# A graph network on one core: the last 68 edge tiles gathered as plain rows while the relation table is made

## The edit

Three parts.

1. The normed rows go, part by part, to a new table `h_table` in memory. GpSimd gathers the source rows of the last 68 tiles from it, before the wait for `rel_table`, and only then the other 1496 tiles from `rel_table`. The 68 raw tiles are converted one every four steps, in steps 16 to 287: TensorE transposes a tile and multiplies it by all 16 matrices (two matmuls of 512 columns), VectorE multiplies the two banks by a mask of the edge's kind and sums over the 16. Steps reach a raw tile through a second table of places (`at2`). Seventeen of the loop's bodies are written out instead of looped.
2. The norm is in eight parts with five square-root calls instead of nine; VectorE evicts nothing until the norm is done. ScalarE evicts all four banks of the first 19 pairs; of the other 30 it evicts two banks and VectorE two.
3. In the attention layers TensorE signals after each two of a step's four sums, and VectorE's additions wait for the half that they read.

```diff
-REL_ENDS = [2, 7, 14, 22, 30, 37, 43, 47, 49]
+REL_ENDS = [3, 10, 18, 26, 34, 41, 46, 49]
+ROOTS = {0: [0], 2: [1, 2], 4: [3, 4], 6: [5, 6], 7: [7]}
+EARLY = {3: 1, 4: 2, 5: 3, 6: 4, 7: 4, 8: 3, 9: 2}
+ALONE = sum(EARLY.values())
+RAW = 68
...
@@ attention_layers, TensorE
-                        last.then_inc(s_ready, 1)
+                            if s % 2 == 1:
+                                last.then_inc(s_ready, 1)
@@ attention_layers, VectorE
+                        if s % 2 == 0:
+                            dve.wait_ge(s_ready, 2 * (g - ADD) + (1 + s // 2))
                         if s == 0:
-                            dve.wait_ge(s_ready, g - (ADD - 1))
...
@@ relations, GpSimd
+            for c in range(REL_PARTS):
+                w = nodes_of(c)
+                pool.wait_ge(node_done, c + 1)
+                pool.dma_start(h_table[w.start * P:w.stop * P, :].rearrange("(w p) f -> p w f", p=P), hv[:, w, :]).then_inc(h_stored, 16)
+            pool.wait_ge(zero_row, 32)
+            pool.wait_ge(h_stored, 16 * REL_PARTS)
+
+            for i in range(RAW):
+                nc.gpsimd.indirect_dma_start(
+                    raw[:, i, :], None, h_table,
+                    bass.IndirectOffsetOnAxis(ap=e["index"][:, NEAR * GROUP + i:NEAR * GROUP + i + 1], axis=0)).then_inc(raw_gathered, 16)
...
-            for q in range(TILE_GROUPS):
+            for q in range(NEAR):
...
+            pool.wait_ge(raw_ready, RAW)
+            pool.sem_inc(landed, RAW_GROUPS)
@@ relations, TensorE
+            def turn_raw(r):
+
+                pe.wait_ge(hT_ready, TURNED + PAIRS + r)
+                nc.tensor.transpose(ps_raw, raw[:, r, :], k["ident"][:, :]).then_inc(hT_ps, 1)
+
+            def project_raw(r):
+
+                pe.wait_ge(hT_ready, TURNED + PAIRS + r + 1)
+                if r >= 1:
+                    pe.wait_ge(raw_ready, r)
+                for n in range(2):
+                    nc.tensor.matmul(banks[5 + n][:, :], raw_T, wrel[0:D, n * 8:n * 8 + 8, :].rearrange("p r f -> p (r f)"),
+                                     start=True, stop=True).then_inc(prod_ps[0], 1)
...
+            for n in range(1, PICKS + 1):
+                for i in range(RING):
+                    if i % 4 == 0:
+                        turn_raw(n * 4 - 4 + i // 4)
+                    if i % 4 == 1:
+                        project_raw(n * 4 - 4 + i // 4)
+                    tiles(n, i, False)
@@ relations, VectorE
+            for j in range(ALONE, PAIRS):
+                evict(j)
...
+            def pick(r):
+
+                for n in range(2):
+                    dve.wait_ge(prod_ps[0], (PAIRS + r) * 2 + n + 1)
+                    mask = chosen[:, r, n * 8:n * 8 + 8].unsqueeze(2).to_broadcast([P, RELS // 2, D])
+                    nc.vector.tensor_tensor(picked[:, n * 8:n * 8 + 8, :], banks[5 + n][:, :].rearrange("p (r f) -> p r f", f=D), mask,
+                                            ALU.mult).then_inc(prod_dve, 1)
+                dve.wait_ge(prod_dve, (PAIRS - ALONE + r) * 2 + 2)
+                nc.vector.tensor_reduce(raw[:, r, :],
+                                        picked.rearrange("p r f -> p f r"), AX_X, ALU.add).then_inc(raw_ready, 1)
```

More of the change, by code:

```diff
@@ L41 @@
 FIN = 2 + 3 * PARTS
-REL_ENDS = [2, 7, 14, 22, 30, 37, 43, 47, 49]
+REL_ENDS = [3, 10, 18, 26, 34, 41, 46, 49]
[3 more added lines that the diff above has]
+RAW = 68
+RAW_GROUPS = RAW // GROUP
+RAW_AT = (WINDOWS * HF - RING * GROUP * P) // D
+NEAR = TILE_GROUPS - RAW_GROUPS
 REL_PARTS = len(REL_ENDS)
@@ L391, in slot_edges @@
         need_row = sb("need_row", [J, P], I32)
+        far = sb("far", [J, P], I32)
+        shift = sb("shift", [J, P], I32)
         reach = sb("reach", [P, 4])
@@ L510, in _ @@
             nc.vector.tensor_scalar(need_row[:, :], need_row[:, :], 1, None, ALU.add).then_inc(tabs_ready, 1)
+            nc.vector.tensor_scalar(far[:, :], run_row[:, :], NEAR * GROUP, None, ALU.is_ge).then_inc(tabs_ready, 1)
+            nc.vector.tensor_scalar(shift[:, :], run_row[:, :], RAW_AT - NEAR * GROUP, None, ALU.add).then_inc(tabs_ready, 1)
+            dve.wait_ge(tabs_ready, 13)
+            nc.vector.tensor_tensor(shift[:, :], shift[:, :], at_row[:, :], ALU.subtract).then_inc(tabs_ready, 1)
+            dve.wait_ge(tabs_ready, 14)
+            nc.vector.tensor_tensor(shift[:, :], shift[:, :], far[:, :], ALU.mult).then_inc(tabs_ready, 1)
+            dve.wait_ge(tabs_ready, 15)
+            nc.vector.tensor_tensor(shift[:, :], shift[:, :], at_row[:, :], ALU.add).then_inc(tabs_ready, 1)
             for r in range(ROUNDS):
@@ L623, in _ @@
             sp.dma_start(d["done"].rearrange("(j e) -> j e", j=4), done_i[:, :]).then_inc(tabs_stored, 16)
-            sp.wait_ge(tabs_stored, 64)
+            sp.wait_ge(tabs_ready, 16)
+            sp.dma_start(d["at2"].rearrange("(j e) -> j e", j=J), shift[:, :]).then_inc(tabs_stored, 16)
+            sp.wait_ge(tabs_stored, 80)
             for name in ("wtab", "at", "need", "done"):
@@ L1111, in step @@
                         if later(n, i, MESSAGE + 2):
-                            act.wait_ge(s_ready, g - MESSAGE - 1)
+                            act.wait_ge(s_ready, 2 * (g - MESSAGE - 1))
                         nc.scalar.activation(msg[:, j % 2, :, :, D],
@@ L1242, in one_hots @@
                     if later(n, i, RING):
-                        dve.wait_ge(s_ready, l * STEPS + n * RING + (i - (RING - 1)))
+                        dve.wait_ge(s_ready, 2 * (l * STEPS + n * RING + (i - (RING - 1))))
                     j = i % RING
@@ L1436, in _, with normed @@
             layer(LAYERS - 1)
-def normed(nc, dve, v, sq, stat, eps_var, std, done, earlier):
+def normed(nc, dve, v, sq, stat, eps_var, std, done, earlier, roots):
     wide = [P, WINDOWS, D]
@@ L1452, in normed @@
     nc.vector.tensor_scalar(stat[:, 1, :], stat[:, 1, :], 1.0 / D, 1e-5, ALU.mult, ALU.add).then_inc(eps_var, 1)
-    dve.wait_ge(std, earlier + 1)
+    dve.wait_ge(std, roots + 1)
     nc.vector.reciprocal(stat[:, 1, :], stat[:, 1, :]).then_inc(done, 1)
@@ L1475, in _ @@
             dve.wait_ge(done, REL_PARTS + 1)
-            normed(nc, dve, v, sq[:, :, :], stat, var_ready, std_ready, done, REL_PARTS)
+            normed(nc, dve, v, sq[:, :, :], stat, var_ready, std_ready, done, REL_PARTS, len(ROOTS))
         @block.scalar
@@ L1488, in _, with relations @@
             sp.wait_ge(stored, 16 * len(parts))
-def relations(nc, k, e, d, t, x, Wrel, rel_table):
+def relations(nc, k, e, d, t, x, Wrel, rel_table, h_table):
     with ExitStack() as ctx:
@@ L1501, in relations @@
         PAIRS = WINDOWS // 2
-        LOW, HOT, RAWS = WINDOWS * HF, RING * GROUP * P, RING * GROUP * D
-        assert HOT + RAWS <= LOW and REL_ENDS[-1] == PAIRS
-        h, acc, banks, index = t["h"], t["acc"], t["banks"], e["index"]
+        LOW, HOT = WINDOWS * HF, RING * GROUP * P
+        PICKS = RAW // 4
+        assert HOT + RING * GROUP * D <= LOW and (LOW - HOT) % D == 0 and RAW <= WINDOWS
+        assert REL_ENDS[-1] == PAIRS and RAW % 4 == 0 and PICKS + 1 < BODIES
+        h, acc, banks = t["h"], t["acc"], t["banks"]
         wrel = sb("wrel", [P, RELS, D])
@@ L1507, in relations @@
         hT = sb("hT_r", [P, 2, P])
+        codes = sb("codes_r", [P, SLOTS], I32)
         room = sb("room", [P, LOW + WINDOWS * D])
@@ L1511, in relations @@
         hot = room[:, 0:HOT].rearrange("p (i s f) -> p i s f", i=RING, s=GROUP)
-        rows = room[:, HOT:HOT + RAWS].rearrange("p (a f) -> p a f", f=D)
+        rows = room[:, HOT:HOT + (RAW_AT + RAW) * D].rearrange("p (a f) -> p a f", f=D)
+        raw = room[:, LOW:LOW + RAW * D].rearrange("p (a f) -> p a f", f=D)
         prod = sb("prod", [P, 2, 2, RELS * D])
@@ L1516, in relations @@
         var = sb("var_r", [P, WINDOWS])
+        rel_i = sb("rel_i", [P, RAW], I32)
+        rel_f = sb("rel_f", [P, RAW])
         ps_hT = [banks[i][:, 0:P] for i in range(2)]
         ps_s = [banks[i][:, 0:GROUP * D].rearrange("p (s f) -> p s f", s=GROUP) for i in range(4)]
+        ps_raw = banks[4][0:D, 0:P]
+        raw_T = hT[0:D, 0, :]
+        picked = prod[:, 0, 0, :].rearrange("p (r f) -> p r f", f=D)
+        chosen = prod[:, 1, :, :].rearrange("p b f -> p (b f)")[:, 0:RAW * RELS].rearrange("p (a r) -> p a r", r=RELS)
         av = acc[:, 0:WINDOWS * HEADS * (D + 1)].rearrange("p (w h f) -> p w h f", w=WINDOWS, h=HEADS)
@@ L1531, in relations @@
         prod_first, prod_act, prod_dve = sem("prod_first"), sem("prod_act"), sem("prod_dve")
+        h_stored, raw_gathered, raw_ready = sem("h_stored"), sem("raw_gathered"), sem("raw_ready")
         gathered, landed = t["gathered"], t["landed"]
@@ L1543, in nodes_of, with second_out @@
             return slice(2 * pairs_of(c)[0], 2 * REL_ENDS[c])
[L1545 to L1549, removed]
+        def second_out(eng, j, n):
+            if j < ALONE:
+                eng.wait_ge(prod_act, j * 2 + n + 1)
+            else:
```

(105 more changed lines are left out.)

7 lines of the change are left out of this document (4 added, 3 removed).

## The computation

```python
x = _layernorm(x + attention_layers(x, src, dst, W, b, attn, Wr))    # three layers, two heads
h = x[src]                                                           # 200,000 rows of 64
m = 0
for r in range(16):
    m = m + where(edge_type == r, 1.0, 0.0)[:, None] * (h @ weight[r])
x = _layernorm(x + segment_sum(m, dst, 12500))
```

## Baseline

| what | value |
|---|---|
| median of three runs | 8675.19 us (8673.29 to 8677.07) |
| the profiled execution | 8675.55 us, span 8673.7 us |
| last addition of layer three, end | about 6434 us |
| VectorE's own work for the norm, 6430 to 6660 us, rows of that stretch summed | about 107 us |
| VectorE's evictions in that stretch | 33.8 us busy, 74.6 us idle before them |
| granted clock of TensorE while the relation rows are gathered | 0.50 |
| GpSimd's indirect DMAs, layers and relations | 4692 and 1564 |

### One profiled run, no edit

One profiled execution on the slowest core, in us unless ns is written; L12 is line 12 of the kernel. 1 busy time (PEld: TensorE's weight loads), 2 busy tenths in 40 slices (PEclk: granted clock), 3 DMA queues, 4 the chain that ended last, 5 costly groups with the idle time before them and its releaser, 6 DMA issues. The chain is left out here.

```text
span 8673.7 us, 215878 instructions
## 1 busy us (share of the span) xinstructions
PE 6264.4 (72%) x46667; PEld 5311.4 (61%) x46668; DVE 5753.6 (66%) x19904; ACT 2991.9 (34%) x10076; POOL 5925.3 (68%) x6280
## 2 busy tenths in 40 slices
PE   4888888889688888888778888888866334444443
PEld 2677777777467777777656777777753333333332
DVE  4777788888677778888867777778874333333334
ACT  1444444444344444444344444444444000000000
POOL 1777777776277777777447777777732777777775
PEclk6999999999699999999879999999987555555555
DMA  3444444443244444444234444444435111111111
GB/s 104 109 110 111 112 113 114 114 116 105 71 110 110 113 112 113 114 114 115 79 96 109 111 112 113 113 114 115 116 105 212 27 27 27 27 27 27 27 27 33
DMA packets 1049569, 807.51 MB, mean 93 GB/s; under 512 B 236049, under 2 KB 935134, under 8 KB 1048274
## 3 DMA queue, kind: packets, MB, share of 16 engines
q0 software_dynamic: 200704, 360.13, 17.4%
q1 hardware_dynamic: 831806, 428.89, 17.2%
q10 hardware_dynamic: 15764, 4.80, 0.2%
HBM read 713.91 MB, written 79.13 MB: 91 GB/s over the span
## 5 line engine op out<-in xcount | busy, mean ns | idle before, releaser
L883 POOL DMA_INDIRECT ring<-table,index x4692 | 4433.7, 945 | 1836.2 <-issue 1787.1
L1596 POOL DMA_INDIRECT room<-rel_table,index x1564 | 1475.7, 944 | 694.9 <-issue 393.7
L1708 PE MATMUL bank<-room 128*128 x3328 | 816.8, 427 | 1152.2 <-POOLq L1586 1058.9
L1277 DVE TENSOR_TENSOR acc<-acc,bank 128x130 f32 x4992 | 1416.8, 284 | 265.3 <-PE bank L976 42.5
L976 PE MATMUL bank<-msg,ring 128*128 128x130 f32 x9984 | 1464.6, 287 | 55.7 <-DVE acc L1277 47.9
L1708 PEld LDWEIGHTS bank<-room 128*128 128x128 f32 x3328 | 740.7, 327 | 1228.9 <-issue 1228.9
L1082 ACT ACTIVATE xs<-ring 128x128 f32 x4992 | 1131.0, 298 | 1043.3 <-POOLq L873 877.9
L1123 ACT ACTIVATE zl<-bank 128x512 f32<-128x512 f32 x1248 | 745.1, 597 | 1779.0 <-PE bank L946 1730.8
L959 PE MATMUL bank<-zl,slide 128*32 128x128 f32 x9984 | 1347.4, 279 | 0.0
L946 PE MATMUL bank<-hotT,xlw 128*128 128x128 f32 x9984 | 1347.4, 279 | 0.0
L976 PEld LDWEIGHTS bank<-msg,ring 128*128 128x128 f32 x9984 | 1253.4, 193 | 95.6 <-DVE acc L1277 66.5
(11 more groups left out here) (217 smaller groups left out, 4003.6 us busy)
## 6 DMA issues: line engine op xcount, KB each, us to landing
xlw<-table SPq DMA_DIRECT2D x4992, 64.0 KB
ring<-table,index POOLq DMA_INDIRECT x4692
rel_table<-prod SPq DMA_DIRECT2D x98, 512.0 KB, 3.5
room<-rel_table,index POOLq DMA_INDIRECT x1564
table<-xl SPq DMA_DIRECT2D x147, 128.0 KB, 1.8
mask_in<-masks SPq DMA_DIRECT2D x624, 24.1 KB
link_in<-chains SPq DMA_DIRECT2D x312, 0.5 KB
masks<-mask SPq DMA_DIRECT2D x1, 2509.0 KB
```

Source lines behind the costliest of these rows:

```text
L883: nc.gpsimd.indirect_dma_start(tiles[:, q % RING * GROUP + s, :], None, table, bass.IndirectOffsetOnAxis(ap=index[:, q * GROUP + s:q * GRO ...
L1277: nc.vector.tensor_tensor(a, a, ps_s[s // 2][:, s % 2, :, :].rearrange("p h f -> p (h f)"), ALU.add).then_inc(acc_done, 1)
L1596: nc.gpsimd.indirect_dma_start(rows[:, q % RING * GROUP + s, :], None, rel_table, bass.IndirectOffsetOnAxis(ap=index[:, q * GROUP + s:q * ...
L1708: done = nc.tensor.matmul(ps_s[i % 4][:, s, :], hot[:, i, s, :], rows[:, bass.ds(ats[s], 1), :].rearrange("p a f -> p (a f)"), start=True, ...
```

## Measured

| | median | lowest to highest |
|---|---|---|
| before (5 runs on the same chip) | 8677.07 us | 8673.29 to 8680.26 us |
| after (5 runs) | 8637.61 us | 8634.92 to 8640.13 us |

What follows compares the result with a forecast made beforehand. The prediction took GpSimd's gathers, 1.248 us each, to set the pace once the relation table is stored. Its terms summed as 8675 - 85 + 43 + 5 - 12 = 8626 us, range 8600 to 8655 in 8 of 10 cases.

Steps and rivals of the forecast that it cites:

- All four terms of the sum: Whole kernel: -85 us for gathers, +43 us behind the last gather, +5 us before the first, -12 us in layers.
- 68 gathers fewer behind the table: Relation stage: GpSimd sets the pace at 1.248 us per gather, so 68 fewer take 85 us off.
- Behind the last gather: Before the final norm: 19 steps at 2.61 us, 50 us; about 55 us instead of 12, giving back 43 us.
- Between the layer and the first relation gather: Norm and table: table bound by stores at 315 GB/s, ending near 6650 us; 5 us added for shared DMA engines.
- The layers: End of each attention layer: half-step signals cut additions' idle time ended by TensorE, 12 us of gain.
- The conversions of the raw tiles: Relation stage: some 4 us of TensorE and 2.5 us of VectorE every 20 us, into idle time.
- All rows were normed: Norm after layer three: 107 us of vector work from 6434, so all rows normed near 6548 us.
- The strongest way to slower: Before the relation gathers: late normed rows or crawling raw gathers move the 85 us ahead; near 8710 us; slower 0.05.

## Looking back

### Why the prediction was right, and where it missed

The prediction was 8626 us, in a range from 8600 to 8655; measured were 8637.61 us, a gain of 39.5 us where 51 were forecast against the same median. Direction and main mechanism were right. All four terms of the sum missed to the same side, one by 1 us and three by 2 to 6 us, and behind the smallest of them stand two larger effects that partly cancel.

The main cause of the gain is the one that was named: GpSimd paces the relation stage at 1.248 us per gather, and 68 gathers fewer behind the table take 83.9 us off (forecast 85). With no tile gathered raw and all else changed the kernel took 8659.97 us, so the raw tiles as a whole are worth 22.4 us by the medians (20 us by the stretches of the two traces); the half-step signals alone gave 10.1 us (8667.07 us against 8677.16), and the new order of norm and table 7.1 us (8667.07 - 8659.97).

So some 64 of the 84 us are paid back by the raw tiles themselves, 49 us behind the last gather and 15 us ahead of the first. Term by term:

- Behind the last gather, forecast +43 us, measured +48.7 us. This is the term that was most mis-sized. The prediction said that 19 more steps would stand there with no gather to hide under, at 2.61 us each, 50 us; that was right, there are 22 instead of 3. But it let 7 us of them overlap with the 12 us that had stood there before, and no row showed such an overlap: only 1 us came off, since the first step starts 1.9 us after the last gather instead of 3.2 us.
- Between the layer and the first relation gather, the prediction took the table as bound by its stores at 315 GB/s and added 5 us for raw rows that share the DMA engines. Measured were +7.1 us, but as the sum of two effects of other sizes: with no raw rows and no table for them this stretch took 211.8 us instead of 226.6, so the sharing costs 14.8 us; and the new order of the norm and the table saves 7.7 us against the 219.5 us of before. The stretch of before, at a share of 0.79, was not at the stores' limit: VectorE's evictions there waited 63.4 us for TensorE's products and 11.2 us for stores. In the new order the stores ran at a share of 0.94 to 0.98 and up to 383 GB/s. That the term came out within 2 us is luck. The Trainium skill, page "DMA: Bandwidth & Descriptors", section "Where 436 GB/s comes from", puts the ceiling of the 16 engines' ports at 435 GB/s, and what binds transfers to and from HBM at about 358 for one core, half of what its memory stack gives two. The 374 and 383 GB/s over 40 us here stay below the first and pass the second, with one core at work, and the measurement decides.
- The layers, forecast -12 us with no working beside it, measured -8.3 us in the profiled execution and 7 to 11 us over all traces with this part. The mechanism held: a step at the end of a layer fell from 4.04 to 3.17 us, as VectorE waits 0.3 to 0.6 us for half of the sums and no longer 1.5 us for all.

The conversions of the raw tiles, forecast to fit into idle time at 4 us of TensorE and 2.5 us of VectorE, took 4.2 and 3.2 us each and left the gathers' pace at 1.249 us. All rows were normed near 6550 us, as forecast (6548), but the first raw gather waited until 6557.5 us for the normed rows to be stored, so the last ended at 6642 instead of 6635 us. The strongest way to slower, raw gathers that crawl among the stores, did not occur: they went at 1.25 us each and ended 11 us before the table. GpSimd's 0.94 us per gather are not the data's time: they were the same beside full stores (a DMA share of 0.98) and with the engines' share at 0.14 to 0.15. The Trainium skill, page "Perfetto Trace Analysis", section "What "DMA-bound" means", calls a kernel bound by the DMA sequencer where the issuing engine's track is solid DMA rows, and says that such a row is the making of descriptors and not the movement of data. This trace agrees: 0.94 of every 1.25 us are such a row.

With 92 raw tiles in place of 68 the kernel took 8643.25 us: the first relation gather moved 18.8 us back since GpSimd had not finished the raw ones, so the gain ends near the point where raw gathers and table end together.

The largest thing left in the change is what a step behind the last gather costs. TensorE's queue loads table entries into registers between the matmuls of two steps. With five loads a step instead of two it took 4.0 us. With one load in the last 16 steps, or with none (fixed places, so that it sums other tiles than it should), and these steps written out of the loop, it took 1.82 us, which is VectorE's work; 16 such steps took 12.9 us off. That VectorE's additions held TensorE, as the trace says, is refuted; how the gain divides between the load and the loop's register arithmetic stays open.

### What to carry to other kernels

One engine here set the pace for a whole stage, and others hid their work beneath it. Taking work from that engine saves its time, but uncovers what was hidden: 1.25 us a tile came off in front, and 0.72 us a tile (48.7 / 68) came back behind. Price such a tail with the step measured where nothing hides it, count the steps, and take nothing off for an overlap that no row shows. Traffic added while the DMA engines are busy delays what they carry, even if the engine that issues it is idle: 3.2 MB cost the table 14.8 us where the engines were full, and 2.2 MB cost it nothing where they were not.

### What the runs showed of the hardware

- A register load from an SBUF table on TensorE's queue took 0.30 to 0.50 us, and the array stood idle for it when it stood between short matmuls: 0.47 us per additional load in a step of four matmuls, 1.96 us at a granted clock of 0.50 (1.2 GHz). One load of four neighbouring entries took 0.33 to 0.50 us, a load of one entry 0.30 to 0.49 us, so packing entries side by side is what makes them cheap. Behind the 3.8 us of a conversion's products the same two loads left no gap: products from 7217.06 to 7220.84 us, the next step from 7220.77 us.
- The label on idle time before a matmul can name an engine that did not release it: 0.65 us "by VectorE's additions" vanished with the additions unchanged.
- GpSimd's packets of raw and normed rows, 1.3 KB in the mean against 3.6 KB of the table's stores, took 12.7% of the DMA engines' time for 9% of the bytes between 6545 and 6645 us.
- The granted clock was 0.50 (1.2 GHz) all through the tail: with TensorE busy for 1.96 of every 2.61 us, and also with steps of 1.82 us and TensorE busy for 27 of 30 us.
